# Causal attention: the mask moves from TensorE products to a VectorE addition, and the row maximum's subtraction moves to GpSimd

**Profile.** One profiled execution on the slowest core, in us unless ns is written; L12 is line 12 of the kernel. 1 busy time (PEld: TensorE's weight loads), 2 busy tenths in 40 slices (PEclk: granted clock), 3 DMA queues, 4 the chain that ended last, 5 costly groups with the idle time before them and its releaser, 6 DMA issues. The chain is left out here.

```text
span 780.5 us, 15286 instructions
## 1 busy us (share of the span) xinstructions
PE 632.9 (81%) x4550; PEld 488.8 (63%) x4551; DVE 386.4 (50%) x1087; ACT 375.4 (48%) x904; POOL 215.1 (28%) x253
## 2 busy tenths in 40 slices
PE   6789788988857129999999999899188757987995
PEld 4644466666647018889998999799055445644553
DVE  0667677878552951111211111111442687589994
ACT  0045467556522415556655666465143635455452
POOL 0050000000000112333433433333230814056654
PEclk8989999999975558999999999999686588777555
DMA  7220000000024801452254323612400000000000
GB/s 237 67 83 1 2 2 2 2 1 3 2 92 147 279 7 32 119 179 40 35 150 118 69 34 103 194 34 34 110 1 0 0 1 1 0 12 18 24 18 25
DMA packets 25743, 44.44 MB, mean 57 GB/s; under 512 B 4937, under 2 KB 21025, under 8 KB 23426
## 3 DMA queue, kind: packets, MB, share of 16 engines
q1 hardware_dynamic: 19126, 34.72, 13.6%
q0 software_dynamic: 6576, 9.19, 6.9%
HBM read 33.51 MB, written 10.38 MB: 56 GB/s over the span
## 5 line engine op out<-in xcount | busy, mean ns | idle before, releaser
L974 PE MATMUL bank<-gathered_T,w 128*128 128x128 f32 x1056 | 128.5, 281 | 9.0 <-issue 8.2
L974 PEld LDWEIGHTS bank<-gathered_T,w 128*128 128x128 f32 x1056 | 126.4, 196 | 13.4 <-issue 10.4
L983 PE MATMUL bank<-w,hidden 128*128 128x256 f32 x528 | 124.9, 379 | 0.0
L922 ACT ACTIVATE hidden<-bank,b 128x128 f32<-128x128 f32 x264 | 95.0, 368 | 28.2 <-PE bank L974 12.2
L983 PEld LDWEIGHTS bank<-w,hidden 128*128 128x128 f32 x528 | 95.2, 190 | 10.2
L947 DVE TENSOR_TENSOR expert_out<-bank,b 128x256 f32<-128x256 f32 x33 | 14.0, 425 | 152.2 <-PE bank L983 130.6
L883 POOL DMA_INDIRECT h_rows<-weighted,scatter_tokens x34 | 54.3, 1598 | 36.8 <-DVE weighted L949 35.9
L922 ACT ACT_TABLE_LOAD x33 | 42.3, 1283 | 22.3 <-issue 19.9
L361 ACT ACTIVATE probs_T<-bank 114x456 f32<-114x456 f32 x64 | 34.8, 545 | 33.4 <-PE bank L491 33.4
L622 POOL MEMSET zero_rows<- 128x264 f32 x1 | 0.3, 318 | 170.0 <-POOLq L352 170.0
L409 DVE TENSOR_REDUCE row_max<-bank 114x4 f32<-114x456 f32 x64 | 40.0, 624 | 13.9 <-PE bank L475 13.9
(11 more groups left out here) (218 smaller groups left out, 1145.7 us busy)
## 6 DMA issues: line engine op xcount, KB each, us to landing
w<-in_w SPq DMA_DIRECT2D x16, 1024.0 KB, 7.2
patches_T<-in_patches SPq DMA_DIRECT2D x3, 768.0 KB, 12.2
x_rows<-moe_rows SPq DMA_DIRECT2D x1, 1848.0 KB
h<-in_h_base SPq DMA_DIRECT2D x2, 896.0 KB
h_rows<-h SPq DMA_DIRECT2D x1, 1792.0 KB
h<-h_rows SPq DMA_DIRECT2D x4, 448.0 KB
out<-out_tile SPq DMA_DIRECT2D x16, 112.0 KB
b<-in_b SPq DMA_DIRECT2D x8, 128.0 KB, 7.2
```

The lines of the kernel that those rows point to most:

```text
L922: act.activation(HB[:, i, :], bank[i % 4][:, at:at + 128], ACT.Gelu, bias=B1[:, s, i:i + 1]).then_inc(hid_ready, 1)
L974: mm = pe.matmul(bank[i % 4][:, at:at + 128], W1[:, s, k, i * 128:i * 128 + 128], GXT[:, k, :], start=k == 0, stop=k == KT - 1)
L983: mm = pe.matmul(bank[5][:, 0:C], HB[:, i, :], W2[:, s, i, :], start=i == 0, stop=i == HT - 1)
```

**Old kernel.**

| | before |
|---|---|
| median of 3 runs (lowest to highest) | 779.26 us (774.27 to 781.43) |
| profiled execution: its time / its span | 782.41 us / 780.5 us |
| mean granted TensorE clock, as a share of full speed | 0.848 |
| TensorE matmul busy (PE) | 632.9 us, 81% |
| VectorE busy (DVE) | 386.4 us, 50% |
| ScalarE busy (ACT) | 375.4 us, 48% |
| GpSimd busy (POOL) | 215.1 us, 28% |
| attention stage, 86 to 206 us of the span: PE / DVE / ACT / POOL busy | 102.61 / 90.69 / 74.90 / 0.00 us of 120 |

**Reference program.**

```python
def _L0_attn_ref(x, Wqkv, bqkv, Wproj, bproj):
    x_proj = x @ Wqkv + bqkv            # split into q, k, v: [B, heads, T, 16]
    ...
    att = jnp.einsum('bhtd,bhsd->bhts', q, k) * (1.0 / jnp.sqrt(jnp.float32(hd)))
    att = jnp.where(causal, att, -jnp.inf)
    att = jax.nn.softmax(att, axis=-1)
    y = att @ v
    y = jnp.transpose(y, (0, 2, 1, 3)).reshape(B, T, C)
    return y @ Wproj + bproj
```

**Change tried.** VectorE adds the float32 mask to the scores as it takes them out of PSUM into PR, takes the maximum from PR, and GpSimd, which had no work in this stage, subtracts the maximum in place. TensorE writes no mask, and may write the next scores once VectorE has added the mask (`s_masked`), where it waited for the subtraction (`s_shifted`) before. The bf16 copies of mask and identity go.

```diff
-            MX = psb("row_max", [T, GB, HQ])
+            MX = psb("row_max", [T, 2, GB, HQ])
...
             with nc.Block() as block:
+                @block.gpsimd
+                def _(pool):
+                    for n in range(N):
+                        for b in range(GB):
+                            p = PR[:, n % 2, b, :].rearrange("p (h s) -> p h s", h=HQ)
+                            pool.wait_ge(max_made, GB * n + b + 1)
+                            pool.tensor_tensor(p, p, MX[:, n % 2, b, :].rearrange("p (h a) -> p h a", a=1).to_broadcast([T, HQ, T]),
+                                               ALU.subtract).then_inc(s_shifted, 1)
+
                 @block.scalar
...
-                    def shift_scores(n, b):
-                        dve.wait_ge(s_in_psum, GB * n + b + 1)
-                        s = bank[b][0:T, 0:GT].rearrange("p (h s) -> p h s", h=HQ)
-                        dve.tensor_reduce(MX[:, b, :], s, AX.X, ALU.max).then_inc(max_made, 1)
+                    def mask_scores(n, b):
                         if n >= 2:
                             dve.wait_ge(t_in_psum, place["p", n - 2, b] + 1)
-                        dve.wait_ge(max_made, GB * n + b + 1)
-                        dve.tensor_tensor(PR[:, n % 2, b, :].rearrange("p (h s) -> p h s", h=HQ), s,
-                                          MX[:, b, :].rearrange("p (h a) -> p h a", a=1).to_broadcast([T, HQ, T]),
-                                          ALU.subtract).then_inc(s_shifted, 1)
+                        dve.wait_ge(s_in_psum, GB * n + b + 1)
+                        dve.tensor_tensor(PR[:, n % 2, b, :], bank[b][0:T, 0:GT], MF[:, :], ALU.add).then_inc(s_masked, 1)
+
+                    def row_max(n, b):
+                        dve.wait_ge(s_masked, GB * n + b + 1)
+                        if n >= 2:
+                            dve.wait_ge(s_shifted, GB * (n - 2) + b + 1)
+                        dve.tensor_reduce(MX[:, n % 2, b, :], PR[:, n % 2, b, :].rearrange("p (h s) -> p h s", h=HQ), AX.X, ALU.max).then_inc(max_made, 1)
+
+                    def maxima(n):
+                        mask_scores(n, 0)
+                        for b in range(GB):
+                            if b + 1 < GB:
+                                mask_scores(n, b + 1)
+                            row_max(n, b)
...
-                            for b in range(GB):
-                                shift_scores(n + 1, b)
+                            maxima(n + 1)
...
                             if n:
-                                pe.wait_ge(s_shifted, GB * (n - 1) + b + 1)
-                            pe.matmul(bank[b][0:T, 0:GT], IB[0:T, 0:T], MK[:, :], start=True, stop=False, skip_group_check=True)
+                                pe.wait_ge(s_masked, GB * (n - 1) + b + 1)
                         for h in range(HQ):
                             r = (HQ * q + h) * T
                             for b in range(GB):
                                 mm = pe.matmul(bank[b][0:T, h * T:h * T + T], QA[32 * b:32 * b + HD, g, r:r + T],
-                                               KVA[32 * b:32 * b + HD, g, r:r + T], start=False, stop=True, skip_group_check=True)
+                                               KVA[32 * b:32 * b + HD, g, r:r + T], start=True, stop=True)
```

More of the change, by code:

```diff
@@ L191, in early_fusion @@
             MF = psb("mask4_f", [T, GT])
-            MK = psb("mask4", [T, GT], BF16)
-            IB = psb("identity_bf", [128, 128], BF16)
             WQP = psb("wq_pairs", [128, KT, NH // 2, 32])
@@ L200, in early_fusion @@
             attn_w_loaded = sem("attn_w_loaded")
-            v_frame_set, mask_made = sem("v_frame_set"), sem("mask_made")
+            v_frame_set = sem("v_frame_set")
             xn_ready, xnT_in_psum, xnT_ready = sem("a_xn"), sem("a_xnT_psum"), sem("a_xnT")
@@ L257, in _ @@
                         dve.wait_ge(attn_w_loaded, 16 * n_loads)
-                        dve.wait_ge(consts_loaded, 16)
-                        dve.tensor_copy(IB[:], ID[:])
-                        dve.tensor_copy(MK[:], MF[:]).then_inc(mask_made, 1)
                         swap = [(r + HD) % 32 for r in range(32)]
@@ L273, in _ @@
                         dve.wait_ge(q_made, NH)
-                        dve.wait_ge(mask_made, 1)
                     @block.tensor
@@ L317, in early_fusion @@
             YNT = psb("y_normed_T", [128, KT, GT])
-            s_in_psum, s_shifted, max_made, p_ready = sem("s_psum"), sem("s_shifted"), sem("max_made"), sem("p_ready")
+            s_in_psum, s_masked, s_shifted, max_made, p_ready = sem("s_psum"), sem("s_masked"), sem("s_shifted"), sem("max_made"), sem("p_ready")
             t_in_psum, t_moved = sem("t_psum"), sem("t_moved")
@@ L437, in add_to_h @@
                             dve.bn_stats(ST[:, b, :], H[:, b, :]).then_inc(st_made, 1)
-                    for b in range(GB):
-                        shift_scores(0, b)
+                    maxima(0)
                     for n in range(N):
```

**Estimate beforehand.** The latency loop through ScalarE's second exponential was taken to set each attention step, 7.26 to 7.35 us against 6.67; 15 intervals at +0.63 give +9.5 us, with 1.3 later and 0.9 sooner at the ends: 788.5 us, range 781 to 796.

**Effect.** Slower: a run takes 2.2% more time than it did.

| | before | after |
|---|---|---|
| median (lowest to highest), 4 runs each | 780.35 us (774.27 to 781.5) | 796.99 us (794.13 to 800.77) |
| ratio to before, 95% interval | | 1.0225, 1.0178 to 1.0271 |
| profiled execution: time / span | 782.41 / 780.5 us | 795.97 / 794.2 us |
| mean granted TensorE clock | 0.848 | 0.816 |
| start of the first scores product to start of the last (15 step intervals) | 114.23 us | 131.97 us |

The kernel became 16.6 us slower. The forecast was 788.5 us, with 781 to 796 as the range.

The account below looks back on a forecast made before the run.

Parts of the forecast that it names:

- TensorE only gains idle time. Later stages keep their length, if the clock stays: Whole kernel: about +9.5 us, all in the attention stage; TensorE gains only idle time, later stages unchanged if the clock stays.
- the chain through ScalarE's second exponential: Attention step: scores, maximum, subtraction, second exponential, y copy and transposes set the step's end, 7.26 to 7.35 us against 6.67.
- VectorE's loop: Attention step: eight VectorE operations of about 0.63 us, then TensorE's scores; the change opens it, to about 0.55 an operation.
- The length of the chain: Plain attention step: 1.08 + 4.17 + 0.05 + 1.96 us gives 7.26 to 7.35 against 6.67, so +0.6 to +0.7.
- the GpSimd subtraction: Attention step: about 1.15 us for 456 elements, from 0.726 at 256 and 1.267 at 512; two with a gap 2.35.
- steps with a projection grow as much: Attention steps with the projection pass through the same exponential and gain as much as plain ones, +0.6 to +0.7 us.
- The sum: 15 step intervals at +0.63 are +9.5 us; last step's fourth exponential 1.3 later, first scores 0.9 sooner; about +9.5 in all.
- The removal of the masks as a gain of 0.95: Attention step, loop through latencies: it loses the masks and the wait for the last subtraction, 0.95 us.
- the two loops that the forecast had called nearly tied: Plain step before the change, 6.67 us: VectorE's operations then scores, against latencies through scores, subtraction, exponential, transposes and masks.
- The way to the other side: If GpSimd's subtraction took 0.63 us or the y copy's place did not bind: step about 6.3 us, kernel 774 us.

**Why the prediction was wrong.**

**The main cause.** The kernel went from 780.35 to 796.99 us, and at least half of this, by estimate two thirds, is TensorE's clock in the attention stage. With the mask products gone and longer waits in their place, TensorE was busy for 5.1 to 5.2 us of a step of 7.0 to 8.1 us at or near the full clock, instead of 5.9 of 6.7 to 6.9, and the granted clock fell again and again from its upper level, 2.4 GHz, to its lower, 1.2 GHz: 0.59 on average over one plain step, where before it was 1.00 in every step up to the start of the last scores. At the lower level the 32 scores products took 1.90 us instead of 1.07 and a plain step 7.9 us instead of 7.04. When eight otherwise useless products a step were put into TensorE's idle time, the kernel took 788.88 us, 8.1 us less, and its clock was 1.00 in every step from the third on. The missing products alone do less: with them left out of the kernel before, and the rest of it kept, one plain step fell to the low clock (7.52 us for 6.40), and 13 of the 15 intervals between scores lost about 1.1 us to it, where the change lost 11.8. The longer waits are needed for the rest.

This agrees with the Trainium skill, TensorE: Matmul & The Clock Gate, What's actually happening, by which "the default state is throttled, and activity releases the throttle". Its section on PSUM-queue depth-cycling has a kernel whose clock swings because TensorE idles briefly and often between groups of products. This trace agrees with that too: in the full-clock step of 7.04 us, and from there to the fall in the next step, no idle stretch of TensorE is longer than 1.54 us.

**The size of each part.** The 15 intervals between the first and the last scores product grew from 114.23 to 131.97 us, by 17.7. With each step from the third on replaced by its length in the kernel with eight filler products, which ran at the full clock, they would sum to 120.2. By this estimate about 6.0 us are the longer chain and about 11.8 the clock. The eight products recovered 8.9 of these, because the first two steps ran at the low clock in that run. The rest of the trace fits: the first scores began 5.2 us earlier in the profiled run (4.3 of them already stood at the first k and v product, at 43.46 us for 47.79; the kernel with eight filler products, which makes the bf16 copies as the kernel before does, had it at 43.30, so these 4.3 do not come from the copies that the change drops), what follows the last scores took 1.2 us longer, and 17.7 less 5.2 plus 1.2 is the 13.7 between the two spans.

**The step that failed** is "TensorE only gains idle time. Later stages keep their length, if the clock stays". The forecast put a condition on the clock of the later stages, and none on the clock of the stage that it was making emptier. Later stages did keep their length, within 1.2 us; the attention stage did not keep its clock, and this cost about 11.8 us where the forecast had nothing. The rows for a warning were at hand: before the change TensorE was busy for 5.94 of 6.67 us in a step, and the forecast left 5.0 us of work in 7.3. They didn't tell how far the clock would fall, but a term for it, and a wider range on the slow side, were due.

**That the chain through ScalarE's second exponential sets the step, and not VectorE's work**: right in kind. VectorE's loop did open: in the full-clock step VectorE was done with the last scores in PSUM at 159.82 us, and TensorE wrote the next at 162.38, and the step still grew. Turning the order of ScalarE's list, with all operations kept, brought the plain step from 7.04 to 5.53 us and the kernel to 767.07 us, 1.6% under the kernel before. So it was the order of this list that bound, not GpSimd's rate. The kernel before was not run with this order, so the 767.07 us do not show that the change pays by itself.

**The length of the chain**, forecast as a step of 7.26 to 7.35 us: 7.04 at the full clock, +0.37 instead of +0.63. From the scores to VectorE's first operation it took 1.16 us (forecast 1.08), from there to the second exponential 3.84 (forecast 4.22), and from that to the next scores 2.04 (forecast 1.96). The mis-sized term is the GpSimd subtraction: 0.946 us busy and 1.00 from one to the next, instead of 1.15 with a gap, which was a line between two other shapes. Thereby the second subtraction ended (160.23 us) just as ScalarE was done with its copy (160.28), and the link was no longer two subtractions but one and then ScalarE's own list. The mask additions and maxima were as forecast (0.624 and 0.617 us, 0.55 from start to start).

**That steps with a projection grow as much**: +0.46 us at the full clock (12.14 for 11.68, in the kernel with eight filler products), but the step behind each took +1.07 there (7.96 for 6.89). VectorE adds the projection and takes statistics before it masks: in the trace after, its first mask addition starts 2.10 us after the scores in such a step, and 1.16 in a plain one.

**The sum** of the forecast does not come out: 9.5 for the intervals, plus 1.3 at the end, less 0.9 at the start is 9.9 us, not 9.5, and 788.5 is 9.2 above the 779.26 it started from. This is small beside the 11.8 of the clock.

**The removal of the masks as a gain of 0.95**: near this on the chain, where the way from the second exponential to the next scores fell from 2.91 to 2.04 us, by 0.87. But with the products alone left out of the kernel before, the plain step was only 0.27 us shorter at the full clock: TensorE then waited for VectorE's subtraction (6.2 us over the stage), the other of the two loops that the forecast had called nearly tied. Over all intervals that run gained 2.1 us; the clock and longer steps behind a projection (7.41 us for 6.89) took the rest. That run's later stages did other work, since its routing changed, and its total is not used.

**The way to the other side**, that the kernel would come to about 774 us if the y copy's place in ScalarE's list did not bind, had the direction and not the size: with this copy and one of the probabilities moved ahead of the first exponential the step was 5.53 us, not 6.3, and the kernel took 767 us.

**What to carry to other kernels.**

A change that takes work off TensorE, whose clock showed two levels here, or puts waits between its groups of products, needs a term for the clock: look at its busy share in one repeating step, not in the whole span, and ask what the change leaves of it. When an operation moves to a slower engine off the busy list, follow the in-order list of whoever waits for it: here the same instructions took 797 us with copies that are ready early behind an exponential that is ready late, and 767 us with them ahead of it. When an experiment leaves out part of a computation on which later stages decide, compare stages and not totals.

**What the hardware showed that was not expected.**

- The clock fell with idle stretches of at most 1.54 us in a plain step and the way to the fall behind it. With as many products as before it fell too, in longer steps (four filler products a step: 0.68 in one step of 7.87 us, 794.88 us for the kernel).
- GpSimd and VectorE did not slow each other. GpSimd's subtraction took 0.946 us, less than the 1.15 that its operations on 256 and 512 elements suggest, whether VectorE worked throughout (32 of the 64) or hardly at all (7 of them). VectorE's maxima took 0.617 us, both the 48 that ran mostly beside a subtraction and the 16 that ran beside none. By the Trainium skill, SBUF — State Buffer, Who interferes with whom, a VectorE instruction with at most one SBUF input and outside the two-port modes does not contend with GpSimd; both of VectorE's operations here have one SBUF input, and the trace agrees.
